# All feed-forward products of an LSTM block moved behind its last step

## What was changed

No FFN product of rows is left inside the waves. A wave keeps its LSTM steps, projection, norms and the rounding of rows, and one of 14 weight pieces, each half as wide. The turned rows of all eight tiles get places of their own, and the weights are turned later (gate and up in waves 4, 6 and 8, down in waves 12, 14 and 15). Behind the last step, all eight tiles run through the FFN; gate and up products alternate between two sets of three banks, of which the second are the LSTM's banks.

```diff
-WP = 7
+WP = T - 2
...
-        gu = ps[:, 3:6].rearrange("p a b -> p (a b)")
+        gu = [ps[:, b:b + GB].rearrange("p a b -> p (a b)") for b in (GB, 0)]
...
GpSimd, in wave t:
-                if t in QUANT:
-                    low_xq(QUANT.index(t))
+                if t >= 6 and t % 2 == 0:
+                    low_xq(t // 2 - 3)
-                if t == 6:
-                    weights_low()
-                if t - 1 in QUANT:
-                    inner_scaled(QUANT.index(t - 1))
+                if t in (11, 13):
+                    weights_low((t - 11) // 2)
...
GpSimd, behind the waves:
             inverse_root(6, 1)
             low_xq(5)
+            inverse_root(6, 1)
+            inner_unit(0)
+            skip(7)
+            inner_scaled(0)
             rows_scaled(6)
+            inner_unit(1)
+            inverse_root(7, 1)
+            inner_scaled(1)
+            inverse_root(7, 1)
+            residual(0)
+            inner_unit(2)
+            residual(1)
             low_xq(6)
+            inner_scaled(2)
             rows_scaled(7)
+            inner_unit(3)
+            residual(2)
+            inner_unit(4)
+            inner_scaled(3)
+            residual(3)
+            low_xq(7)
+            for j in range(4, TILES):
+                if j + 1 < TILES:
+                    inner_unit(j + 1)
+                inner_scaled(j)
+                residual(j)
...
ScalarE, behind the waves:
+            for j in range(1, TILES):
+                keep_hqt(j)
+                if j + 2 < TILES:
+                    tanh_gate(j + 2)
+                keep_down(j)
...
VectorE, behind the waves:
+            for j in range(3, TILES):
+                if j + 1 < TILES:
+                    inner_scales(j + 1)
+                inner_round(j)
...
TensorE, behind the waves:
             turn_state1(T - 2)
+            layer1(T - 1)
             turn_xq(5)
-            layer1(T - 1)
-            turn_hq(4, 7)
-            gate_up(5)
+            gate_up(0)
             turn_state1(T - 1)
             projection(7)
+            gate_up(1)
+            gate_up(2)
+            for j in range(TILES):
+                turn_hq(j)
+                if j + 3 < TILES:
+                    gate_up(j + 3)
+                down(j)
+                if j == 1:
+                    turn_xq(6)
+                if j == 3:
+                    turn_xq(7)
```

More of the change, by code:

```diff
@@ L65, in program @@
         gu_parts = sb("gu_parts", [P, 2, DC, 2 * INNER], F32R)
-        xq_parts = sb("xq_parts", [P, 2, 2, DC, P], F32R)
-        sb("gap3", [P, 32768 - 13472 - 2 * DC * 2 * INNER - 4 * DC * P])
+        sb("gap3", [P, 24704 - 13472 - 2 * DC * 2 * INNER])
+        xq_parts = sb("xq_parts", [P, TILES, 2, DC, P], F32R)
+        sb("gap4", [P, 32768 - 28800])
         xin = arena[:, 0:8192].rearrange("p (s k c r) -> p s k c r", s=KQ, k=BS // KQ, c=DC)
@@ L87, in program @@
         experts = arena[:, 21920:26016].rearrange("p (c e d) -> p c e d", c=DC, e=E)
-        wgu_t = arena[:, 21920:24736].rearrange("p (c i) -> p c i", c=DC)
+        wgu_t = arena[:, 21888:24704].rearrange("p (c i) -> p c i", c=DC)
         xtp = sb("xtp", [P, DC, SEQ + ROWS])
@@ L128, in program @@
         cst = sb("cst", [P, 2, DC * SEQ])
-        ff = arena[:, 24736:28256].rearrange("p (a i) -> p a i", a=5)
+        ff = arena[:, 0:3520].rearrange("p (a i) -> p a i", a=5)
         ff_steps, ff_tanh = ff[:, 3], ff[:, 4]
-        ff_scale = arena[:, 28256:28256 + 3 * 2 * INNER // BLK]
-        xq_raw = arena[:, 20128:20640].rearrange("p (s c r) -> p s c r", s=2, c=DC)
+        ff_scale = arena[:, 3520:3520 + 3 * 2 * INNER // BLK]
+        xq_raw = arena[:, 20640:21152].rearrange("p (s c r) -> p s c r", s=2, c=DC)
         attw_flat = attw[:, :, :, :].rearrange("p k c d -> p (k c d)")
@@ L286, in weight_blocks, with xq_place @@
             return of_piece(w_ff, p, WN).rearrange("p (b k) -> p b k", k=BLK)
-        QUANT = (7, 8, 10, 12, 14, 16)
+        def xq_place(j):
+            return xq_parts[:, (0, 1, 4, 5, 6, 7, 2, 3)[j]]
         def loads(c, q):
@@ L494, in times_blocks, with weights_low @@
                 pool.tensor_tensor(xb, xb, bc(factors.unsqueeze(2), [P, n // BLK, BLK]), ALU.mult).then_inc(ready, 1)
[L496 to L500, removed]
+            def weights_low(cc):
+                pool.wait_ge(gu_high, cc + 1)
+                pool.tensor_tensor(gu_parts[:, 1, cc], wgu_t[:, cc], gu_parts[:, 0, cc].bitcast(F32), ALU.subtract
+                                   ).then_inc(gu_low, 1)
             def low_xq(j):
@@ L504, in low_xq @@
                 pool.wait_ge(xqt_ready, j + 1)
-                pool.tensor_tensor(xq_parts[:, j % 2, 1], xq_raw[:, j % 2], xq_parts[:, j % 2, 0].bitcast(F32),
+                pool.tensor_tensor(xq_place(j)[:, 1], xq_raw[:, j % 2], xq_place(j)[:, 0].bitcast(F32),
                                    ALU.subtract).then_inc(xq_low, 1)
@@ L547, in _ @@
                     inverse_root(t // 2 - 2, 1)
-                if t == 6:
-                    weights_low()
-                if t - 1 in QUANT:
-                    inner_scaled(QUANT.index(t - 1))
+                if t in (11, 13):
+                    weights_low((t - 11) // 2)
                 if t >= 5 and t % 2:
                     rows_scaled((t - 5) // 2)
-                if t in (9, 11, 13, 15):
-                    residual((t - 9) // 2)
                 if t >= 3 and t % 2:
                     skip((t - 3) // 2)
-                if t in QUANT:
-                    inner_unit(QUANT.index(t))
-            inverse_root(6, 1)
             inverse_root(6, 1)
             low_xq(5)
+            inverse_root(6, 1)
+            inner_unit(0)
+            skip(7)
+            inner_scaled(0)
             rows_scaled(6)
-            skip(7)
+            inner_unit(1)
[5 more added lines that the diff above has]
+            residual(1)
             low_xq(6)
[L566 to L569, removed]
+            inner_scaled(2)
             rows_scaled(7)
-            low_xq(7)
[L572 to L579, removed]
+            inner_unit(3)
[3 more added lines that the diff above has]
+            residual(3)
+            low_xq(7)
+            for j in range(4, TILES):
[3 more added lines that the diff above has]
+                residual(j)
         @block.scalar
@@ L702, in gelu @@
                     e.wait_ge(skip_added, j - 1)
-                e.activation(gelu_out[:, j % 2], ps[:, 0 if j == TILES - 1 else 6, 0:D], ACT.Gelu).then_inc(gelu_ready, 1)
+                e.activation(gelu_out[:, j % 2], ps[:, 6, 0:D], ACT.Gelu).then_inc(gelu_ready, 1)
             def exp_back():
@@ L710, in keep_gu, with high_gu @@
                 w = min(4, GU - 4 * n)
-                banks = (5, 7) if n == 1 else (3, 4)
                 for cc in range(DC):
-                    ins = e.activation(wgu_t[:, cc, 512 * n:512 * n + P * w], ps[:, banks[cc], 0:P * w], ACT.Identity)
+                    ins = e.activation(wgu_t[:, cc, 512 * n:512 * n + P * w], ps[:, 3 + cc, 0:P * w], ACT.Identity)
                 ins.then_inc(wqt_ready, 1)
[L716 to L719, removed]
+            def high_gu(cc):
+                if cc == 0:
+                    e.wait_ge(wqt_ready, 3)
+                e.activation(gu_parts[:, 0, cc], wgu_t[:, cc], ACT.Identity).then_inc(gu_high, 1)
             def keep_dn(i):
@@ L736, in keep_xq @@
                 e.wait_ge(xqt_turned, j + 1)
-                src = ps[:, 5, 0:D].rearrange("p (c r) -> p c r", c=DC)
+                if j >= 2:
+                    e.wait_ge(xq_low, j - 1)
+                src = ps[:, (7 if j == 5 else 6) if j >= 5 else 5, 0:D].rearrange("p (c r) -> p c r", c=DC)
                 e.activation(xq_raw[:, j % 2], src, ACT.Identity).then_inc(xqt_raw, 1)
-                e.activation(xq_parts[:, j % 2, 0], src, ACT.Identity).then_inc(xqt_ready, 1)
+                e.activation(xq_place(j)[:, 0], src, ACT.Identity).then_inc(xqt_ready, 1)
             def tanh_gate(j):
@@ L744, in tanh_gate @@
                     e.wait_ge(gu_used, j)
-                e.activation(ff_tanh, gu[:, 0:INNER], ACT.Tanh, scale=0.5).then_inc(tanh_ready, 1)
+                e.activation(ff_tanh, gu[j % 2][:, 0:INNER], ACT.Tanh, scale=0.5).then_inc(tanh_ready, 1)
             def keep_hqt(j):
@@ L763, in _ @@
                     keep_state1(t - 2)
-                if t in QUANT:
-                    keep_xq(QUANT.index(t))
+                if t >= 6 and t % 2 == 0:
+                    keep_xq(t // 2 - 3)
                 lstm_act(0, t + 1)
@@ L768, in _ @@
                     last_norm((t - 5) // 2)
[L769 to L773, removed]
-                lstm_tanh(0, t + 1)
[L775 to L781, removed]
+                lstm_tanh(0, t + 1)
@@ L782, in _ @@
+                if t:
                     lstm_act(1, t)
+                keep_state0(t)
+                if t:
                     lstm_tanh(1, t)
[L784 to L790, removed]
```

(121 more changed lines are left out.)

## What the kernel has to compute

```python
h = _L0_tok_ref(x, ...)                                  # pooling, projection, norm, positions
h = h + _L0_attn_ref(_layernorm(h, axis=-1), ...)        # a recurrent mix
h = h + _L0_ffn_ref(_layernorm(h, axis=-1), ...)         # 8 experts
h = h + _L1_attn_ref(_layernorm(h, axis=-1), ...)        # the LSTM, 16 steps, below
h = h + _L1_ffn_ref(_layernorm(h, axis=-1), ...)         # the FFN, below

# _L1_attn_ref, with x its input
for l, (w_ih, w_hh, bias) in enumerate(layer_params):    # two layers, in each of the 16 steps
    gates = x @ w_ih.T + h @ w_hh.T + bias
    i_g, f_g, g_g, o_g = jnp.split(gates, 4, axis=-1)
    c = f_g * c + i_g * g_g                              # exp(i), exp(f), tanh(g), sigmoid(o)
    h = o_g * jnp.tanh(c)
    x = h
out = layernorm(gelu(lstm_out @ proj_w.T + proj_b) + input_seq) * ln_g + ln_b

# _L1_ffn_ref, I = 704
gate = fp4_linear(x, w_gate)                             # both operands rounded, blocks of 16
y = fp4_linear(x, w_up)
out = fp4_linear(jax.nn.silu(gate) * y, w_down)
```

## Baseline

| | us |
|---|---|
| median of three runs | 567.42 (566.64 to 567.45) |
| profiled execution | 568.27 |
| its span | 566.5 |
| TensorE busy | 475.5 |
| VectorE busy | 418.2 |
| GpSimd busy | 227.9 |
| ScalarE busy | 169.9 |
| a turn of a rounded tile (`turn_hq`), in the chain at 532.86 | 0.67 |
| a `residual`, at 538.07 | 0.73 |

### Its profile

The page is one execution under the profiler, slowest core; times in us unless marked ns, Lnnn a source line. Parts: engine busy times, 40 slices in busy tenths (PEclk is TensorE's granted clock), DMA queues, the critical chain, the costliest instruction groups (busy, mean ns, idle before and its releaser), DMA issues.

```text
span 566.5 us, 5611 instructions
## 1 busy us (share of the span) xinstructions
PE 475.5 (84%) x1936; PEld 304.2 (54%) x1936; DVE 418.2 (74%) x737; ACT 169.9 (30%) x359; POOL 227.9 (40%) x205
## 2 busy tenths in 40 slices
PE   5989999998797989959677898899989989692726
PEld 4878888887442557857542233244444434352514
DVE  3489999798589959876665886588868687767170
ACT  0123433233022124520011243753525253431111
POOL 1545555373312424870536771353231323223231
PEclk9999999999898977967898998998999999897767
DMA  8999997511920000100000000000000000000000
GB/s 328 423 423 420 422 371 311 207 45 44 438 116 1 2 0 0 38 0 0 2 0 0 1 1 1 0 1 1 1 10 0 11 1 10 9 1 10 0 9 19
DMA packets 8139, 52.08 MB, mean 92 GB/s; under 512 B 936, under 2 KB 1968, under 8 KB 2992
## 3 DMA queue, kind: packets, MB, share of 16 engines
q1 hardware_dynamic: 8112, 51.74, 22.6%
HBM read 50.69 MB, written 1.05 MB: 91 GB/s over the span
## 4 chain that ended last, share of the span: by engine, by line
PE 43%; DVE 34%; ACT 8%; issue 5%; DMA 5%; POOL 4%; SPq 1%; DVEq 0%; POOLq 0%; ACTq 0%
PE ps L1295 15%; PE ps L1358 8%; PE ps L1259 6%; PE ps L1444 6%; DMA arena<-in_x 5%; PE ps L1522 4%; DVE attw L1123 2%; DVE bst L836 2%; DVE cst L1132 2%; DVE xn L866 2%; DVE pooled L1130 2%; DVE pooled L1128 1%; DVE arena L949 1%; POOL rs L384 1%; DVE arena L992 1%
## 5 line engine op out<-in xcount | busy, mean ns | idle before, releaser
L1295 PE MATMUL ps<-arena 128*128 128x256 f32 x512 | 115.1, 387 | 8.3 <-DMA arena<-in_x 8.2
L1295 PEld LDWEIGHTS ps<-arena 128*128 128x128 f32 x512 | 99.1, 194 | 23.4 <-DMA arena<-in_x 9.5
L392 POOL TENSOR_TENSOR arena<-arena,pooled 128x2048 f32<-128x2048 f32 x16 | 58.9, 3684 | 64.6 <-DVE pooled L923 64.6
L1444 PE MATMUL ps<-arena,h0T 128*64 128x512 f32 x248 | 63.5, 637 | 1.7 <-ACT h0T L690 1.4
L614 ACT ACTIVATE arena<-arena 128x2048 f32<-128x2048 f32 x16 | 30.6, 1911 | 89.1 <-POOL arena L392 89.1
L918 DVE TENSOR_REDUCE pooled<-arena 128x128 f32<-128x2048 f32 x16 | 36.4, 2278 | 19.2 <-DMA arena<-in_xg 19.2
L1358 PE MATMUL ps<-high,x_high_low 128*128 128x512 f32 x128 | 44.3, 468 | 4.8 <-DVE h L1053 4.8
L494 POOL TENSOR_TENSOR arena<-arena 128x704 f32<-128x704 f32 x16 | 22.7, 1421 | 58.1 <-DVE arena L1177 36.1
L921 DVE TENSOR_REDUCE pooled<-arena 128x128 f32<-128x2048 f32 x16 | 36.4, 2277 | 4.2 <-PE ps L1259 4.2
L930 DVE TENSOR_REDUCE pooled<-arena 128x128 f32<-128x2048 f32 x16 | 36.4, 2278 | 1.4 <-ACT arena L614 1.4
L1522 PE MATMUL ps<-gu_parts,xq_parts 128*128 128x512 f32 (+1 forms) x144 | 34.8, 398 | 1.5 <-ACT xq_parts L739 1.5
(11 more groups left out here) (175 smaller groups left out, 817.9 us busy)
## 6 DMA issues: line engine op xcount, KB each, us to landing
arena<-in_xg SPq DMA_DIRECT2D x16, 1024.0 KB, 15.6
arena<-in_x SPq DMA_DIRECT2D x15, 1024.0 KB, 13.7
arena<-in_lstm_w SPq DMA_DIRECT2D x1, 4096.0 KB, 22.7
arena<-in_convw SPq DMA_DIRECT2D x3, 1024.0 KB, 16.9
arena<-in_experts SPq DMA_DIRECT2D x1, 2048.0 KB, 7.7
arena<-in_w_gu SPq DMA_DIRECT2D x1, 1408.0 KB, 10.7
params<-in_params SPq DMA_DIRECT2D x1, 1038.0 KB, 25.3
arena<-in_convw SPq DMA_DIRECT2D x2, 512.0 KB, 6.1
```

Source lines behind the costliest of these rows:

```text
L392: pool.tensor_tensor(xg[n % XG], xg[n % XG], bc(mean[:, c % 2, cc * CR + r0:cc * CR + r0 + P].unsqueeze(2), [P, P, BS]), ALU.subtract).the ...
L1295: ins = e.matmul(ps[:, 2 * (c % 2) + o, 0:CR], convw[:, k, cc, o * P:(o + 1) * P], xin[:, k // 4, k % 4, cc], start=(k == 0 and cc == 0), ...
L1444: ins = e.matmul(ps[u * SEQ:(u + 1) * SEQ, bank], src[:, cc], lstm_w[:, w, cc, u], start=(start and cc == 0), stop=(stop and cc == DC - 1))
```

## Measured

New time over old: 1.0111, so slower.

The changed kernel took 572.94 us (median of four runs, 570.65 to 573.63), the kernel before 567.03 us beside it (565.68 to 567.45): a ratio of 1.0111, with a 95% interval of 1.0086 to 1.0136. The profiled execution of the changed kernel, 570.65 us, was the fastest of its four; its span was 568.8 us. One of the four executions of the kernel with GpSimd's order alone, told further down, ran at a granted clock of 0.738 and took 617.9 us where the other three took 553.4 to 554.2, so the trace read there is of a later execution of the same kernel.

A forecast was written before the change was run, and what follows sets the result against it. The prediction took GpSimd's order, neither TensorE nor VectorE alone, to bound the tail. LSTM products ending at 467, a tail of 104 and 2 for clock gave 573 us, range 557 to 588.

The forecast's parts named there:

- The GpSimd tie: Behind the waves: residual(j), waiting for down(j), precedes inner_unit(j+2) and inner_scaled(j+1) on GpSimd, about 12 us per tile.
- all seven steps: In the tail: after the first scaled tile, the seven others follow in about 78 us, less at the end.
- The way to a faster kernel: In the tail: GpSimd's order does not bind, a tile costs VectorE's 8.5 us; tail 86, about 553 us; faster 0.3.
- The clock: Over the kernel: the pauses of TensorE may cost clock; 2 us were added.
- the predicted 106: Behind the last LSTM products: a tail of 104 us where it was 67, and 2 us for clock.
- The waves: LSTM waves without FFN: 22.4 us a pair, so twelve waves take 134 instead of 157 us.
- The way from the last wave's first VectorE instruction to the end of the LSTM products: End of the LSTM: this stretch falls from 19.6 us to about 11.5.
- The narrower weight pieces: In the first waves: the narrower pieces give about 1 us.
- The sum: Whole kernel: 467 + 104 + 2 = 573 us, slower by about 1%; slower was given 0.64.
- an LSTM end: End of the waves: the last LSTM products end near 467 instead of 499 us.

## Review

### Why the prediction held, and where its terms were off

The cause of the outcome. In the profiled executions, taking the FFN out of the waves ended the LSTM 46.7 us earlier (last products at 452.5 instead of 499.2 us), and the tail behind it grew by 49.0 us (116.3 instead of 67.3); the median time rose from 567.0 to 572.9 us. Up to the turn of tile 2 (tiles counted from 0) VectorE set the pace of that tail, busy 34.0 of the 37.2 us from 457.9 to 495.1. From there on no engine was full, because GpSimd ran the addition of the rows of tile j (`residual`) ahead of the multiplications that the next tile needed, and the addition had to wait for tile j's last product, which TensorE ran behind the gate and up products of tile j+3. With nothing changed but GpSimd's order, the tail took 100.7 us and the kernel 554.0 us, 2.2% less than before the change: that one order cost 19 us, the slower products behind its pauses included, and turned a gain into a loss. With ScalarE's tanh moved ahead of its copies as well, the tail took 93.3 us and the kernel 548.9 us. What remains of the growth, some 26 us, is put down to the work moved, and no run takes it apart: eight tiles' gate and up products behind the waves and not three, eight last products and not four, and VectorE busy for 66.6 us of that tail where it was 32.5.

The GpSimd tie, predicted at about 12 us a tile: right in kind. The step was named before it ran, and the changed kernel's chain passes through it, at 15.0, 14.5, 13.4, 12.4 and 9.8 us a tile from tile 2 on. That moving GpSimd's order alone removed 19 us shows it. It did not hold for all seven steps that the prediction counted: the first two, of 12.1 us each from turn to turn, lie in the part that VectorE fills. The way to a faster kernel that the prediction named, GpSimd's order not binding, with a tail of 86 and about 553 us, came out at 554.0 us with that order changed, but not by its terms: the LSTM ended at 450.7 and not 467 us, and the tail took 100.7 us, since another round of waits, through ScalarE's copies and tanh, then kept the steps at 10.6 us. VectorE's 8.5 us a tile in that rival stands on no row; in a round of the changed kernel it was busy 6.2 us.

The clock, taken as 2 us: too small. In the chain of the changed kernel three gate and up products take 6.00, 5.53 and 5.14 us, two last products 5.80 and 4.64, and three turns 1.54 to 1.55, where the same pieces take 3.85, 2.80 and 0.88 us at a granted clock of 1.00 in the kernel with both orders changed. That is 5.1 + 4.8 + 2.0 = about 12 us up to the last tile. The granted clock in the tail was 0.78 against 0.90. The pauses that the tie makes thus lengthen the products inside it: the tail was 116 us and not the predicted 106. The kernel before had shown such pieces in its own tail, at a granted clock of 0.76, while the prediction priced gate and up at 3.8 to 4.1 and the last product at 2.8 us from rows up to 507 us (its chain of waits; line 1522 gate and up, line 1259 the last product):

```profile
526.61 6.25 PE ps L1522 x18
...
550.61 5.31 PE ps L1259 x12
```

The waves, predicted at 22.4 us a pair, from two early waves of 21.1 plus 1.3 for the turning and splitting of weights: too long. They took 20.8 us. The early waves from which the price was read held weight pieces twice as wide, which GpSimd and VectorE worked through beside the steps. The same pair, waves 3 and 4, took 18.8 us with the narrow pieces, and 21.1 again when 7 wide pieces were put back into the changed kernel. Over six pairs the price was 9.5 us too high. The way from the last wave's first VectorE instruction to the end of the LSTM products, predicted at 11.5, took 12.5 us.

The narrower weight pieces, taken as a gain of 1 us ahead of and in the first waves: the gain at wave 3 was 7.3 us (315.07 instead of 322.34), but it was lent, not given. With 7 pieces put back into the changed kernel, wave 3 came 5.5 us later, the LSTM products ended at 452.8 instead of 452.5, and the kernel took 571.0 us, which can't be told from 572.9. So the narrower pieces earned nothing that can be measured.

The sum: an LSTM end 14.5 us earlier than predicted (452.5 for 467) and a tail 10.3 us longer (116.3 for 106) nearly cancelled. The sum was built from times in the trace, so what it forecast is the span: 573 against 568.8 us. The median of 572.9 met the forecast because the execution takes 1.8 us more than its span and the median lay 2.3 us above the profiled execution. The two halves were each off by 10 us or more, and the closeness is luck. The direction rested on the GpSimd tie, which was right; but each of the two errors is larger than the 5.9 us by which the kernel became slower, so that the direction needed their cancelling too.

### What to carry to other kernels

When work is gathered into one stretch to make it denser, walk through the in-order programs of all engines round the loop: a late step of tile j (a store, an addition) that stands ahead of an early step of tile j+1 closes a ring (a round of waits from one tile to the next), and the ring's length, not the busiest engine, sets the pace. In the trace the sign is a stretch in which no engine is full and one little-used engine waits long ahead of a small instruction (GpSimd for 36.4 of 52 us ahead of additions of 0.7 to 1.5 us). Look at the stretches of a tail one by one: here VectorE all but filled 37 us near its start, and the ring ruled only behind them. Cutting a ring shows the next one, so price the second before quoting the gain.

### What the runs showed of the hardware

The clock fell where pauses came back with every tile, and held where there were hardly any. TensorE in the changed kernel from the turn of tile 5 to that of tile 6, then in the kernel with both orders changed from turn 3 to turn 4 (length, busy times of TensorE, its weight loads, VectorE, ScalarE and GpSimd, then the granted clock):

```profile
535.80:548.20 12.40, 6.66 (x18) 4.30 (x18) 7.44 (x11) 1.94 (x5) 4.18 (x4) 0.55 0.03 11
```

```profile
505.70:513.60 7.90, 7.88 (x38) 6.24 (x38) 6.19 (x10) 1.25 (x4) 3.38 (x4) 1.00 0.06 19
```

With TensorE busy 6.7 of 12.4 us the granted clock was 0.55, close to the lower of its two levels (1.2 GHz); busy throughout, it was 1.00 (2.4 GHz). The clock does not go by the busy share of the same stretch, though. In the kernel with both orders changed, from turn 5 to turn 6, TensorE was busy 3.9 of 8.0 us at a granted clock of 0.96:

```profile
523.00:531.00 8.00, 3.92 (x18) 2.72 (x18) 6.20 (x10) 1.30 (x4) 3.41 (x4) 0.96 0.05 16
```

The slow pieces came behind it: the next turn took 1.54 us where this one had taken 0.87, and the next last product 4.84 instead of 3.05. So a tie between engines is paid twice, once as a pause and once as a slower product behind it.

The Trainium skill, page "TensorE: Matmul & The Clock Gate", Part 1, says that the throttled state is the default and that activity releases it. The trace agrees: the last product took 2.80 us behind gate and up products, and 5.25 us in the changed kernel with the last product put ahead of gate and up, where only a turn stood between it and a pause. The same part puts the cost of the ramp at under 1% of a typical kernel's span; it says so of the warm-up at a kernel's start. In the chain here, where the pause comes back with every tile, the slow products come to about 12 us of 569, or 2%.
